# Two GNN layers on eight cores: the first layer's work put in another order, tile by tile

## The edit

- Loads: row 0's two halves of x first, then the four adjacency tiles, then both halves of row 1 and W0; every load is contiguous in HBM.
- First norm of row 0: the centred tile lies in PSUM (`first_norm`) in place of SBUF. First norm of row 1: ScalarE does it whole (scale and shift into PSUM), and a second ScalarE copy rounds it; VectorE subtracts.
- Second norm, both rows: ScalarE writes `hn` with relu, scale and shift, then copies it rounded; VectorE subtracts (`norm_rest`). VectorE no longer forms `xn` itself. Row 1's is issued ahead of slot 0 in place of in it.
- TensorE: row 1's first product is done feature half by feature half (`mix_first`), each over all nodes; slot 0's product goes node tile by node tile (`mix_tile`), both feature halves in turn, the turn of the state between tiles 1 and 2. 23 warm-up turns in place of 20.
- Gate weights: the first half is loaded into `w_sum`, the second added by an accumulating DMA from GpSimd's queue, in place of a GpSimd add.

```diff
-            load_x(0, 0)
-            load_adj(0)
-            load_adj(1)
-            load_x(0, 1)
-            load_adj(2)
-            load_adj(3)
-            load_x(1, 0)
+            load_x(0, 0)
+            load_x(0, 1)
+            for k in range(T):
+                load_adj(k)
+            load_x(1, 0)
+            load_x(1, 1)
             sp.dma_start(w_sum[:, W0], l0_weight).then_inc(w_loaded[W0], 16)
-            load_x(1, 1)
...
-                pool.tensor_tensor(w_sum[:, w], gate_raw[:, g, 0], gate_raw[:, g, 1],
-                                   ALU.add).then_inc(w_sum_ready[w], 1)
+                pool.dma_start(w_sum[:, w], gate_weights[g, 1], accum_op=ALU.add).then_inc(w_sum_ready[w], 16)
...
+            def mix_first(j):
+                for i in (HIHI, HILO, LOHI):
+                    for k in range(T):
+                        mm = mix(1, 1, j, k, i, start=(k == 0 and i == HIHI), stop=(i == LOHI and k == T - 1))
+                mm.then_inc(adj_done, 1)
+
+            def mix_tile(k):
+                for j in range(J):
+                    if k == 0:
+                        pe.wait_ge(a_lo_ready, j + 1)
+                    for i in (HIHI, LOHI, HILO):
+                        mm = mix(2, 0, j, k, i, start=(k == 0 and i == HIHI), stop=(k == T - 1 and i == HILO))
+                    if k == T - 1:
+                        mm.then_inc(adj_done, 1)
...
+            mix_first(1)
+            mixed_ready(1, 0)
+            for t in range(T):
+                for i in (HIHI, HILO, LOHI):
+                    project(1, t, 0, i)
+            mixed_ready(1, 1)
+            for t in range(T):
+                for i in (HIHI, HILO, LOHI):
+                    mm = project(1, t, 1, i)
...
+            mix_tile(0)
+            mix_tile(1)
+            turn_first()
+            mix_tile(2)
+            mix_tile(3)
...
+            def norm_whole(k, b):
+                s = k % 2
+                act.wait_ge(shift_ready[k], b + 1)
+                for t in range(b * HALF, (b + 1) * HALF):
+                    source, to = (xs[s][:, t, :], first_norm(s, t)) if k == 1 else (x2[s][:, t, :], hn[s][:, t, :])
+                    if k == 1:
+                        act.wait_ge(nat_lo_ready, t + 1)
+                    act.activation(to, source, ACT.Relu, bias=shift[:, k, t:t + 1],
+                                   scale=rstd[:, k, t:t + 1]).then_inc(hn_ready[k], 1)
+                for t in range(b * HALF, (b + 1) * HALF):
+                    act.wait_ge(hn_ready[k], t + 1)
+                    act.activation(nat_hi[s][:, t, :], first_norm(s, t) if k == 1 else hn[s][:, t, :],
+                                   ACT.Copy).then_inc(nat_hi_ready, 1)
...
             split_adj(0)
+            norm_centred(0)
             split_adj(1)
-            norm_first(0, 0)
+            norm_centred(1)
             split_adj(2)
             split_adj(3)
-            norm_first(0, 1)
+            norm_whole(1, 0)
             split_weight(W0)
-            norm_first(1, 0)
+            norm_whole(1, 1)
             split_mixed(0, 0)
             split_mixed(0, 1)
             split_weight(U3)
-            norm_first(1, 1)
             split_mixed(1, 0)
+            norm_whole(2, 0)
+            norm_whole(2, 1)
             split_mixed(1, 1)
-            norm_second(2, 0)
-            norm_second(2, 1)
+            first_state(0)
             split_weight(W4)
-            first_state(0)
+            norm_whole(3, 0)
+            norm_whole(3, 1)
             for c in range(SLOTS):
                 slot(c)
...
+            norm_begun(0, 0)
+            center(0)
+            norm_begun(0, 1)
+            center(1)
+            centred_rest(0)
+            norm_begun(1, 0)
+            centred_rest(1)
             adj_rest(3)
+            norm_shift(1, 0)
+            norm_begun(1, 1)
+            norm_rest(1, 0)
+            norm_shift(1, 1)
+            norm_rest(1, 1)
             split_mixed(0, 0)
             split_mixed(0, 1)
+            weight_rest(dve, U3)
+            split_mixed(1, 0)
             residual(0, 0)
+            norm_begun(2, 0)
             residual(0, 1)
+            norm_begun(2, 1)
             norm_shift(2, 0)
+            norm_shift(2, 1)
+            norm_rest(2, 0)
             split_mixed(1, 1)
+            norm_rest(2, 1)
             residual(1, 0)
+            norm_begun(3, 0)
             residual(1, 1)
+            norm_begun(3, 1)
             split_state(0, 0)
+            norm_shift(3, 0)
+            norm_shift(3, 1)
+            norm_rest(3, 0)
+            norm_rest(3, 1)
```

More of the change, by code:

```diff
@@ L38 @@
 BIAS_Z, BIAS_R, BIAS_V = range(3)
+GATES = ((W4, 1), (W3, 0), (W5, 2))
 def adjacency_blocks_kernel(nc, x, adj_t, l0_weight, l0_bias, gate_weights, u_weights, gate_biases, out):
-    ROWS, _, T, D = x.shape
+    ROWS, J, _, HALF, D = x.shape
+    T = J * HALF
     N = T * P
-    J = D // P
-    HALF = T // J
     STEPS = 3
@@ L76, in adjacency_blocks_kernel, with first_norm @@
         proj_bank = [ps_z, ps_v]
+        def first_norm(s, t):
+            return (ps_z + ps_v)[t][:, s * D:(s + 1) * D]
         ident = sb("ident", [P, P])
@@ L125, in adjacency_blocks_kernel @@
         rstd = sb("rstd", [P, NORMS, T])
-        shift = sb("shift", [P, ROWS, T])
+        shift = sb("shift", [P, NORMS, T])
         table_probe = sb("table_probe", [P, 1])
@@ L149, in adjacency_blocks_kernel @@
         gate_bias_ready = sem("gate_bias_ready")
-        stats_ready, var_ready, vareps_ready, rstd_ready, shift_ready, xn_ready, xb_ready, x2_ready = (
-            sem(f"{k}_ready") for k in ("stats", "var", "vareps", "rstd", "shift", "xn", "xb", "x2"))
+        stats_ready, var_ready, vareps_ready, rstd_ready = (
+            [sem(f"{k}_ready{n}") for n in range(NORMS)] for k in ("stats", "var", "vareps", "rstd"))
+        centred = sem("centred")
+        shift_ready, hn_ready = ([sem(f"{k}_ready{n}") for n in range(NORMS)] for k in ("shift", "hn"))
+        xb_ready, x2_ready = ([sem(f"{k}_ready{s}") for s in range(ROWS)] for k in ("xb", "x2"))
         adj_done, proj_done, turned = sem("adj_done"), sem("proj_done"), sem("turned")
@@ L238, in load_x @@
             def load_x(s, b):
-                sp.dma_start(xs[s][:, half(b), :], x[s, :, half(b), :]).then_inc(x_loaded[s][b], 16)
+                sp.dma_start(xs[s][:, half(b), :], x[s, b]).then_inc(x_loaded[s][b], 16)
             def load_adj(k):
-                sp.dma_start(adj_raw[:, k, :], adj_t[:, k, :]).then_inc(adj_loaded[k], 16)
+                sp.dma_start(adj_raw[:, k, :], adj_t[k]).then_inc(adj_loaded[k], 16)
             load_x(0, 0)
-            load_adj(0)
-            load_adj(1)
             load_x(0, 1)
-            load_adj(2)
-            load_adj(3)
+            for k in range(T):
+                load_adj(k)
             load_x(1, 0)
+            load_x(1, 1)
             sp.dma_start(w_sum[:, W0], l0_weight).then_inc(w_loaded[W0], 16)
-            load_x(1, 1)
             sp.dma_start(bias_row[:], l0_bias.partition_broadcast(P)).then_inc(bias_row_loaded, 16)
[L254 to L258, removed]
+            sp.dma_start(w_sum[:, U3], u_weights[0]).then_inc(w_loaded[U3], 16)
+            for w, g in GATES:
+                sp.dma_start(w_sum[:, w], gate_weights[g, 0]).then_inc(w_loaded[w], 16)
+            sp.dma_start(w_sum[:, U5], u_weights[1]).then_inc(w_loaded[U5], 16)
             sp.dma_start(bias_raw[:], gate_biases).then_inc(gate_bias_loaded, 16)
@@ L321, in adj_rest, with add_gate @@
                                    ALU.subtract).then_inc(adj_lo_ready[k], 1)
-            def gate_sum(w, g):
+            def add_gate(w, g):
                 pool.wait_ge(w_loaded[w], 16)
-                pool.tensor_tensor(w_sum[:, w], gate_raw[:, g, 0], gate_raw[:, g, 1],
-                                   ALU.add).then_inc(w_sum_ready[w], 1)
+                pool.dma_start(w_sum[:, w], gate_weights[g, 1], accum_op=ALU.add).then_inc(w_sum_ready[w], 16)
             def add_bias(s, b):
-                pool.wait_ge(xn_ready, T * s + HALF * (b + 1))
+                if s == 0:
+                    pool.wait_ge(centred, HALF * (b + 1))
+                else:
+                    pool.wait_ge(stats_ready[1], b + 1)
+                    pool.wait_ge(hn_ready[1], HALF * (b + 1))
                 for t in range(b * HALF, (b + 1) * HALF):
                     ins = pool.tensor_tensor(xs[s][:, t, :], xs[s][:, t, :], bias_row[:], ALU.add)
-                ins.then_inc(xb_ready, 1)
+                ins.then_inc(xb_ready[s], 1)
             pool.wait_ge(consts_ready, 1)
             inverse_std(0, 0)
+            inverse_std(0, 1)
+            adj_rest(0)
             adj_rest(1)
-            inverse_std(0, 1)
+            inverse_std(1, 0)
             adj_rest(2)
-            inverse_std(1, 0)
+            inverse_std(1, 1)
             weight_rest(pool, W0)
@@ L344, in _ @@
             add_bias(0, 0)
-            inverse_std(1, 1)
```

(146 more changed lines are left out.)

81 lines of the change are left out of this document (11 added, 70 removed).

## What the kernel has to compute

```python
h = relu(layernorm(x))                     # x: (16, 512, 256), adj: (512, 512)
x = x + (adj @ h) @ weight + bias          # layer 0
h = relu(layernorm(x))
g = h                                      # layer 1, three steps
for _ in range(3):
    a = adj @ g                            # in_mat == out_mat == adj
    av = concat([a, a])
    z = sigmoid(av @ W3.T + b3 + g @ U3.T + bu3)
    r = sigmoid(av @ W4.T + b4 + g @ U3.T + bu3)
    v = tanh(av @ W5.T + b5 + (r * g) @ U5.T + bu5)
    g = (1 - z) * g + z * v
x = x + g
```

## Baseline

| what | value |
|---|---|
| time, median of 3 runs | 162.26 us (162.22 to 162.39) |
| the profiled execution: span of its slowest core | 160.2 us (cores 157.4 to 160.2) |
| TensorE busy in it | 146.9 us, 92% of the span |
| VectorE busy | 114.7 us, 72% |
| ScalarE busy | 76.6 us, 48% |
| GpSimd busy | 34.9 us, 22% |
| mean granted TensorE clock, slowest core (7) / fastest core (6) | 0.954 / 1.000 |

### One profiled run, no edit

The page is one execution under the profiler, slowest core; times in us unless marked ns, Lnnn a source line. Parts: engine busy times, 40 slices in busy tenths (PEclk is TensorE's granted clock), DMA queues, the critical chain, the costliest instruction groups (busy, mean ns, idle before and its releaser), DMA issues.

```text
span 160.2 us, 2547 instructions; the slowest of 8 cores (157.4 to 160.2 us)
## 1 busy us (share of the span) xinstructions
PE 146.9 (92%) x652; PEld 119.3 (74%) x652; DVE 114.7 (72%) x228; ACT 76.6 (48%) x138; POOL 34.9 (22%) x53
## 2 busy tenths in 40 slices
PE   5559999767999999999999999999999999999990
PEld 5437797636788888788888788888878888887890
DVE  0368989999478969678585886729676396544884
ACT  3156522651159566366434764248642395133831
POOL 1138691891725000400040000400004000000000
PEclk9965999995699999999999999999999999999998
DMA  4899800000002200312012110221102211012003
GB/s 116 178 223 323 297 16 0 0 2 0 2 0 58 62 17 0 82 50 56 13 33 73 43 51 4 49 61 53 35 0 59 56 45 41 0 53 80 4 0 131
DMA packets 9646, 9.48 MB, mean 59 GB/s; under 512 B 2272, under 2 KB 7264, under 8 KB 9632
## 3 DMA queue, kind: packets, MB, share of 16 engines
q1 hardware_dynamic: 8992, 8.66, 19.2%
q0 software_dynamic: 640, 0.66, 1.7%
HBM read 4.59 MB, written 1.05 MB: 35 GB/s over the span
## 4 chain that ended last, share of the span: by engine, by line
PE 74%; DVE 7%; issue 7%; DMA 6%; SPq 2%; ACT 1%; DVEq 1%; POOL 0%; ACTq 0%; POOLq 0%
PE ps_a L398 22%; PE ps_z L408 7%; PE ps_z L407 7%; PE ps_z L409 7%; PE ps_v L408 6%; PE ps_v L407 6%; PE ps_v L409 6%; DMA xs<-x 6%; PE ps_r L408 4%; PE ps_r L407 3%; PE ps_r L409 3%; DVE stats L725 2%; DVE xn L762 1%; SPq L242 1%; DVE nat_lo L771 1%
## 5 line engine op out<-in xcount | busy, mean ns | idle before, releaser
L378 POOL DMA_DIRECT2D staging<-staging x16 | 7.9, 499 | 64.1 <-DVE staging L818 64.1
L398 PE MATMUL ps_a<-adj_hi,nat_hi 128*128 128x512 f32 x56 | 17.6, 437 | 3.8 <-ACT nat_hi L594 3.8
L398 PE MATMUL ps_a<-adj_hi,nat_lo 128*128 128x512 f32 x56 | 18.1, 441 | 2.4 <-DVE nat_lo L771 2.4
L608 ACT ACTIVATE a_hi<-ps_a 128x512 fp32r<-128x512 f32 x14 | 8.3, 598 | 24.4 <-PE ps_a L398 24.4
L779 DVE TENSOR_TENSOR a_lo<-ps_a,a_hi 128x512 fp32r<-128x512 f32 x14 | 9.5, 685 | 12.6 <-ACT a_hi L608 12.6
L398 PE MATMUL ps_a<-adj_lo,nat_hi 128*128 128x512 f32 x56 | 17.2, 434 | 0.0
L398 PEld LDWEIGHTS ps_a<-adj_hi,nat_hi 128*128 128x128 f32 x56 | 11.7, 213 | 6.7 <-issue 4.0
L398 PEld LDWEIGHTS ps_a<-adj_hi,nat_lo 128*128 128x128 f32 x56 | 11.6, 210 | 6.6 <-issue 4.0
L846 DVE TENSOR_TENSOR r<-ps_r,hu 128x512 f32<-128x512 f32 x12 | 8.3, 692 | 9.1 <-PE ps_r L409 9.1
L398 PEld LDWEIGHTS ps_a<-adj_lo,nat_hi 128*128 128x128 f32 x56 | 12.0, 214 | 3.1
L647 ACT ACTIVATE r<-r,gate_bias 128x512 f32<-128x512 f32 x12 | 8.5, 724 | 11.5 <-DVE r L846 11.5
(11 more groups left out here) (107 smaller groups left out, 352.6 us busy)
## 6 DMA issues: line engine op xcount, KB each, us to landing
staging<-staging SPq DMA_DIRECT2D x60, 32.0 KB, 1.9
gate_raw<-gate_weights SPq DMA_DIRECT2D x3, 512.0 KB, 9.7
xs<-x SPq DMA_DIRECT2D x4, 256.0 KB, 7.9
staging<-adj_t SPq DMA_DIRECT2D x4, 256.0 KB, 6.7
outs<-xs SPq DMA_DIRECT2D x32, 32.0 KB, 1.9
staging<-staging POOLq DMA_DIRECT2D x20, 32.0 KB, 1.8
w_sum<-u_weights SPq DMA_DIRECT2D x2, 256.0 KB, 10.0
out<-outs SPq DMA_DIRECT2D x2, 256.0 KB, 2.0
```

What stands on the lines that cost most here:

```text
L378: pool.dma_start(landed_square(e, (e + 2) % G), state_square(e, (e + 2) % G)).then_inc(opposite_moved[c], 16)
L398: return pe.matmul(mix_bank[q][j][:], rows[s][:, k, tile(j)], columns[:, k, :], start=start, stop=stop, skip_group_check=True)
L608: act.activation(to, sums, ACT.Copy).then_inc(a_hi_ready, 1)
```

## On the chip

Run time went up by 3.3%.

| what | before | after |
|---|---|---|
| median of the runs | 162.31 us (162.22 to 162.39) | 167.39 us (167.37 to 167.76) |
| ratio, with its 95% interval | | 1.033 (1.0306 to 1.0355) |
| profiled execution: span of its slowest core | 160.2 us | 165.8 us |
| mean granted TensorE clock over the dies | 0.975, 0.975 | 0.953, 0.954 |
| start of slot 0's reset-gate product | 46.62 us | 51.67 us |

What follows compares the result with a forecast made beforehand. The start of slot 0's reset-gate product, first of TensorE's unbroken run, was taken to set the time. 2.2 us later, 4 won, about 3 lost: 1.2 to 1.5 us later, so 163.6 us, range 160.3 to 166.0.

Steps and rivals of the forecast that it cites:

- What counts is when slot 0's reset-gate product starts: TensorE has no idle time and full clock from 47 us, work untouched; before, this product started at about 46.8 us.
- Row 0's projection starts near 23.4 us in place of 21.2: On ScalarE row 0's split sums stand behind row 1's whole norm, near 21.4 us, not 18.2; projection 2.2 us later.
- 4 us won between row 0's projection and the end of slot 0's product: From row 0's projection start to slot 0's product end, removed VectorE and GpSimd work was put at 4 us.
- a wait of about 4 us ahead of row 1's second projection half: TensorE waits about 4 us, as row 1's second split stands behind eight ScalarE passes of row 0's second norm.
- The gain itself: Before slot 0's product ends: slow VectorE rests, VectorE's own normalised tiles and GpSimd's weight adds go, put at 4 us.
- About 3 us lost at row 1's second norm: Eight ScalarE passes, 4.4 us, before slot 0's split; it ends near 48 us, TensorE idle over 2 us; about 3 lost.
- The waits may bring the half clock back: TensorE's added waits before the reset-gate product may return it to half clock; no size was given.
- The way to the other side: Row 1 normalised sooner, VectorE and ScalarE not slowing each other, full clock through the first layer: 160.8 us; faster 0.34.

## Looking back

### Why the prediction was wrong in size, and right in direction

Forecast were 163.6 us, with 160.3 to 166.0 as the range; the kernel before took 162.31 us and the changed one 167.39.

The main cause of the 5.1 us: in ScalarE's program the split of row 1's second feature half was put behind row 0's whole second norm, and TensorE stood still for 6.5 us in front of it. With only that split moved ahead of the norm, on ScalarE and VectorE, the kernel took 1.0021 times the time before (0.9989 to 1.0054) in place of 1.033. The loss around that wait is made of three things, which overlap, so their shares do not add up:

- The order itself. With the bias additions moved away and the held shift gone, TensorE still waited 3.7 us there.
- A shift of 2 elements per partition on VectorE, which took 3.53 us. It started 0.15 us into GpSimd's issue of the last gate DMA and ended with the last of four bias additions. Moving the additions away brought the ratio to 1.0177, moving the DMA issues behind them to 1.0171.
- The half clock after the gap: filled with 48 idle transposes, the same kernel took 1.0253.

The steps of the prediction, one by one, on the slowest core of each kernel:

- *What counts is when slot 0's reset-gate product starts.* Right: it starts 5.05 us later, the kernel takes 5.1 us more.
- *Row 0's projection starts near 23.4 us in place of 21.2, since row 0's split stands behind row 1's norm in ScalarE's list: 2.2 us later.* The size came out (23.30 us), the reason did not. That split was forecast near 21.4 us, came at 19.59 and was done at 21.57, and TensorE did not wait for it. It waited 1.8 us for row 1's rounded tiles before that, and from 20 to 24 us its granted clock was 0.57.
- *4 us won between row 0's projection and the end of slot 0's product.* This is the step that failed. That stretch became 1.1 us longer (22.6 to 23.7 us). The prediction named a wait of about 4 us ahead of row 1's second projection half, which lies in this stretch, but its sum (2.2 later, 4 won, about 3 lost) has no term for it. The wait was 6.5 us: the prediction had counted eight passes of the norm and taken the shifts as free. It had seen that VectorE is slow beside GpSimd, and applied that only to the large instructions that the change removes, not to the tiny one that it puts on the path.
- *The gain itself* was there. Before, TensorE waited 2.4 us for the slow rests and 1.1 us for VectorE's own normalised tiles. Without the 6.5 us the stretch would be 5.4 us shorter than before; and with the split moved ahead of the norm and the last gate DMA issued behind the additions, it measured 16.5 us in place of 21.6 (median of the eight cores).
- *About 3 us lost at row 1's second norm, with TensorE idle for over 2 us ahead of the reset-gate product.* Less: from the end of slot 0's product to the reset gate it took 4.6 us in place of 2.8, with 1.6 us of idle time. Moving that norm into slot 0 took this wait away and the kernel slowed to 1.0481 times the time before, since the splits of W5 and U5 then came late (a wait of 2.2 us).
- *The waits may bring the half clock back.* They did, and no time had been set for it: about 1.2 us by the ratios of the filled gap, 1.7 us by its traces.
- *The way to the other side: row 1 is normalised sooner, the engines slow each other less.* This was real as well: row 1's statistics start at 11.31 us in place of 12.98. With row 1's second split moved ahead of row 0's norm and the last gate DMA issued behind the additions, the rest of the change shows as a gain: 0.9905 of the time before (0.988 to 0.993).

So the terms measured 2.1 later, 1.1 lost and 1.8 lost, 5.05 us together, where 2.2 later, 4 won and 3 lost were forecast. Had the named wait of 4 us stood in the sum, it would have come to 5.2 us or a little more, next to the measured 5.1; but that would have been luck in part, as that wait is put too short, and the gain without it and the second loss are not the sizes forecast either.

The Trainium skill, "SBUF — State Buffer", section "SBUF: two separate sides", says that VectorE and GpSimd share a pair of ports under an exclusive lock, held for a whole instruction, and that a VectorE instruction with two SBUF inputs blocks against a GpSimd instruction that reads SBUF. The shift has two SBUF inputs, and the trace agrees in kind: 0.61 us beside one addition where it is 0.16 us alone. In length it does not: 3.53 us is four additions, not one, and by its record the shift had started 0.47 us before the first of them; there the measurement decides. Why a DMA issue ahead of the additions makes this difference was not shown; only that both were there in each of the four kernels that held the shift for 3.3 us or more, and that taking away either ended it.

### What to carry to other kernels

Before putting work ahead of a split that TensorE waits for, write down when that split's input is ready and what stands before it in its engine's list: here the sum was ready at 29 us and its split ran at 35.8. Look also at the tiny instructions on the path (shifts, scales of a few elements) and at what GpSimd does at that moment; four additions in a row, right behind a DMA issue, turned 0.16 us into 3.5 here. When a prediction names a wait, give it a term in the sum: a wait of 4 us was named here and left out. A large reordering can hold a gain and a larger loss at once, and one or two lines moved at a time separate them.

### What the runs showed of the hardware that was not expected

- VectorE's shift of 128x2 elements took 3.53 us (3.34 in another kernel) when it started during GpSimd's issue of an accumulating DMA directly followed by four additions; 0.41 to 0.62 us when it started during the first addition; 0.16 us beside the DMA issue alone.
- VectorE's rest of a centred tile that lies in PSUM took 0.44 us beside GpSimd's `adj_rest`. In the kernel before, the rest of a tile in SBUF took 1.3 us beside GpSimd's instructions on the weights, and 0.36 us with GpSimd idle.
- 48 transposes of the identity in TensorE's gap (0.11 us each) kept the granted clock at 1.00 from 30 to 40 us; without them it was 0.70 over the same stretch of the changed kernel.
